# A new order of units in four engine programs of a GNN, LSTM and expert kernel

### What does this kernel compute?

```python
x = layernorm(x)                                  # [32, 256, 128]; the block's result is added to x
h = relu(einsum('ts,bsh->bth', adj, x @ Wg0 + bg0))
h = relu(einsum('ts,bsh->bth', adj, h @ Wg1 + bg1))
for p in 1, 2, 3, 4:                              # windows of p tokens
    last = lstm_last(Wih[p-1], Whh[p-1], ..., windows_of(h, p))
    h[:, p-1::p] = last                           # feeds the windows of the next p
x = x + h
# experts: layernorm again, top-1 of 32 by a router, 128 -> 32 -> 128
idx = argmax(xf @ router_w.T + router_b)
out = relu(relu(xf @ W1[idx] + b1[idx]) @ W2[idx] + b2[idx])
x = x + out
```

### Which lines change?

The four lists of `ORDER` are written in a new order. No unit is added or left out, no instruction or wait inside a unit is changed, and the DMA queue's own program is as it was.

```diff
@@ -157,24 +157,24 @@
 
 ORDER = {
     "PE":
-        "warm10 t0 gb wc t2 t1 u0 t3 u1 u2 y0 y1 y2 z0 u3 z2 z1 a0 a1 y3 X00 z3 X10 a2 a3 X20 X30 X40 X50 Et0 X41  "
-        "H41 Ex0 X51 El0 H51 Eo0 Ew00 Ew01 Eb00 Eb01 X60 Et1 Eb02 X61 H61 Eb03 Ex1 X62 El1 H62 Eq00 Eo1 Eq01 Eq02  "
-        "Eb10 X63 Eb11 X64 Et2 H64 Eb12 Eq03 X65 Ex2 H65 Eb13 El2 X66 H66 Eq10 Eo2 Eq11 Eq12 Eb20 Et3 Eq13 Eb21 Eq20  "
-        "Eb22 Ex3 Eq21 Eb23 El3 Ew31 Eq22 Ew30 Eo3 Eq23 Eb30 Eb31 Eb32 Eq30 Eb33 Eq31 Eq32 Eq33",
+        "warm10 t1 wc gb t0 t2 t3 u1 u0 u2 u3 y0 y1 z0 y2 a0 y3 z1 X00 a1 z2 z3 X10 a2 a3 X20 X30 X40 X50 Et0 X41 H41  "
+        "Ex0 X51 El0 H51 Ew01 Eo0 Ew00 Eb00 Eb01 X60 Et1 Eb02 X61 H61 Ex1 Eb03 X62 El1 H62 Eq00 Eo1 Eq01 Eb10 Eb11  "
+        "X63 Eq02 Et2 X64 H64 Eq03 Ex2 Eb12 X65 H65 El2 Eb13 X66 H66 Eo2 Eq10 Eq11 Eb20 Eb21 Et3 Eq12 Eq13 Eb22 Eb23  "
+        "Ex3 Eq20 Eq21 El3 Eq22 Ew31 Eq23 Eo3 Ew30 Eb30 Eb31 Eb32 Eb33 Eq30 Eq31 Eq32 Eq33",
     "ACT":
-        "load table t0 wc gb t1 t2 y0 t3 lw0 adj y1 y2 a0 ew0 ew1 a1 y3 ew2 G00 G10 a2 T00 T10 a3 lw1 G20 G30 T20  "
-        "T30 lw2 G40 hb0 T40 G50 eb hb1 T50 G41 Ex0 hb2 T41 hb3 lw3 G51 Eo0 T51 lw4 Em00 G60 T60 Em01 Em02 ew3 G61  "
-        "Ex1 T61 Em03 G62 Eo1 T62 Em10 G63 T63 G64 T64 Em11 Em12 Ex2 G65 Em13 T65 G66 Eo2 T66 Em20 Em21 Ex3 Em22  "
-        "Em23 Eo3 Em30 Em31 Em32 Em33",
+        "load table wc t1 t0 t2 gb t3 y0 adj lw0 y2 y1 a0 y3 G00 a1 T00 ew0 ew1 G10 a2 lw1 a3 T10 G20 G30 T20 T30 hb0  "
+        "G40 hb1 hb2 lw2 T40 G50 T50 eb hb3 Ex0 G41 T41 G51 ew2 Eo0 T51 lw3 Em00 G60 ew3 T60 Em01 Em02 G61 lw4 Ex1  "
+        "T61 Em03 G62 Eo1 T62 Em10 Em11 G63 T63 G64 Ex2 T64 G65 T65 Em12 Em13 G66 Eo2 T66 Em20 Em21 Ex3 Em22 Em23 Eo3  "
+        "Em30 Em31 Em32 Em33",
     "DVE":
-        "ls0 ls1 ls3 ls2 u0 u1 u2 z0 u3 z1 a0 z2 eb0 a1 eb1 eb2 z3 C00 C10 a2 K00 a3 K10 eb3 C20 C30 K20 K30 eb4 C40  "
-        "Es0 K40 C50 En0 b1 K50 C41 Ex0 K41 Ep0 Eg0 Ec0 Er0 Eh0 C51 L41 K51 L51 Em00 Es1 C60 K60 L60 Em01 En1 Em02  "
-        "C61 Ex1 K61 L61 Ep1 Eg1 Ec1 Er1 Eh1 C62 Em03 K62 L62 C63 Em10 K63 L63 Es2 C64 En2 K64 L64 Em11 Em12 Ex2 C65  "
-        "Ef0 Ep2 K65 L65 Eg2 Ec2 Er2 Eh2 C66 K66 L66 Em13 Es3 Ef1 Em20 En3 Em21 Ex3 Em22 Ep3 Eg3 Ec3 Er3 Eh3 Em23  "
+        "ls0 ls2 ls1 ls3 u0 u1 u2 u3 z0 a0 z1 C00 a1 K00 z2 z3 C10 a2 eb0 a3 eb1 eb2 K10 C20 C30 K20 K30 C40 Es0 K40  "
+        "eb3 eb4 C50 En0 K50 b1 Ex0 C41 Ep0 Eg0 K41 Ec0 Er0 Eh0 C51 L41 K51 L51 Em00 Es1 C60 K60 L60 En1 Em01 Em02  "
+        "C61 Ex1 K61 L61 Ep1 Eg1 Ec1 Em03 Er1 Eh1 C62 K62 L62 Em10 Em11 C63 Es2 K63 L63 En2 C64 Ex2 K64 L64 Ef0 C65  "
+        "Ep2 Eg2 K65 Ec2 L65 Er2 Eh2 Em12 C66 Em13 K66 L66 Em20 Es3 Em21 Ef1 En3 Ex3 Em22 Em23 Ep3 Eg3 Ec3 Er3 Eh3  "
         "Ef2 Em30 Em31 Em32 Em33 Ef3",
     "Pool":
-        "const0 lp0 lp1 const1 lp2 gbias lp3 mask lw0a lw0b ew0a ew0b ew1a ew1b ew2a ew2b e10 lw1a lw1b e20 e11 e12  "
-        "e13 lw2a lw2b p0 hb0 hb1 e21 hb2 e22 hb3 e23 e30 e31 lw3a lw3b p1 ew3a lw4a e4 ew3b lw4b p2 p3",
+        "const0 mask lp0 lp1 lp2 lp3 lw0a lw0b const1 gbias ew0a ew0b ew1a ew1b lw1a e10 e20 e11 e12 e13 hb0 hb1 hb2  "
+        "p0 lw1b lw2a hb3 e21 e22 e23 e30 e31 lw2b lw3a lw3b p1 ew2a ew2b ew3a lw4a e4 lw4b ew3b p2 p3",
 }
```

### What did one profiled run look like?

How to read it: one execution, slowest core, us unless ns; L and a number is a source line. 1 busy time by engine, 2 the same in 40 slices (tenths; PEclk the granted TensorE clock), 3 DMA queues, 4 the chain that set the end, 5 groups by cost and what they waited for, 6 DMA issues and landing times.

```text
span 90.5 us, 1758 instructions; the slowest of 8 cores (89.1 to 90.5 us)
## 1 busy us (share of the span) xinstructions
PE 83.3 (92%) x576; PEld 73.9 (82%) x576; DVE 62.4 (69%) x172; ACT 51.3 (57%) x125; POOL 35.4 (39%) x77
## 2 busy tenths in 40 slices
PE   4999999869949999889999999999999999999970
PEld 1358998668928888769999998999999989999960
DVE  1057635279975798995898895759998698484640
ACT  0514361499999996847785474547673622415410
POOL 7019990199997879057430006630000002000000
PEclk9999999999999999999999999999999999999999
DMA  0798998800000000000000000000001001000201
GB/s 0 186 340 184 325 304 300 295 33 0 0 4 7 0 0 0 0 0 7 0 0 0 0 0 0 7 0 0 0 0 58 0 11 58 0 0 0 65 0 58
DMA packets 2715, 5.07 MB, mean 56 GB/s; under 512 B 433, under 2 KB 1170, under 8 KB 2578
## 3 DMA queue, kind: packets, MB, share of 16 engines
q1 hardware_dynamic: 2416, 4.56, 16.5%
q10 hardware_dynamic: 290, 0.39, 1.5%
HBM read 4.43 MB, written 0.52 MB: 55 GB/s over the span
## 4 chain that ended last, share of the span: by engine, by line
PE 70%; DMA 14%; ACT 4%; SPq 3%; DVE 3%; issue 2%; DVEq 0%
DMA ew_raw<-in_expert_w 14%; PE bank L525 7%; PE bank L526 7%; PE bank L527 7%; PE bank L636 6%; PE bank L781 4%; PE bank L782 4%; PE bank L785 4%; PE bank L647 4%; PE bank L763 4%; PE bank L681 3%; PE bank L682 3%; PE bank L686 3%; PE bank L692 2%; PE bank L577 2%
## 5 line engine op out<-in xcount | busy, mean ns | idle before, releaser
L881 ACT ACTIVATE gact<-bank,gbias 128x256 f32<-128x256 f32 (+1 forms) x52 | 21.4, 493 | 10.8 <-PE bank L686 7.8
L901 ACT ACTIVATE hm_hi<-bank 128x512 fp32r<-128x512 f32 x16 | 9.2, 595 | 6.2 <-PE bank L527 5.5
L928 DVE SCALAR_TENSOR_TENSOR hm_lo<-bank,hm_hi 128x512 fp32r<-128x512 f32 x16 | 10.7, 685 | 1.6 <-ACT hm_hi L901 1.5
L449 POOL TENSOR_TENSOR x2T<-h_of_p,xT 128x64 f32<-128x64 f32 (+6 forms) x18 | 7.0, 413 | 12.2 <-DVE h_of_p L1029 12.2
L421 POOL TENSOR_TENSOR ve<-mv,eps 128x2 f32<-128x2 f32 x8 | 1.8, 227 | 20.6 <-DVE mv L937 20.6
L781 PE MATMUL bank<-hm_hi,ew_hi 128*128 128x256 f32 x32 | 8.9, 302 | 0.0
L525 PE MATMUL bank<-xn2T_hi,ew_hi 128*128 128x256 f32 x24 | 8.8, 365 | 0.0
L782 PE MATMUL bank<-hm_hi,ew_lo 128*128 128x256 f32 x32 | 8.2, 279 | 0.0
L887 ACT ACTIVATE tc<-cell 128x256 f32<-128x256 f32 (+1 forms) x15 | 6.4, 434 | 2.8 <-DVE cell L1003 2.1
L429 POOL TENSOR_TENSOR lw_lo<-lw_raw,lw_hi 128x256 fp32r<-128x256 f32 x10 | 7.9, 802 | 0.0
L636 PE MATMUL bank<-h_of_p,lw_whole 128*128 128x256 f32 x28 | 6.8, 382 | 1.2 <-DVE h_of_p L1029 1.2
(11 more groups left out here) (140 smaller groups left out, 240.1 us busy)
## 6 DMA issues: line engine op xcount, KB each, us to landing
lw_raw<-in_lstm_w SPq DMA_DIRECT2D x5, 256.0 KB, 11.5
ew_raw<-in_expert_w SPq DMA_DIRECT2D x1, 1040.0 KB, 12.8
x_nat<-in_x_nat SPq DMA_DIRECT2D x2, 256.0 KB, 4.8
lw_whole<-in_lstm_w SPq DMA_DIRECT2D x2, 256.0 KB, 7.4
xT<-in_xT SPq DMA_DIRECT2D x1, 512.0 KB, 9.3
out_x<-x_nat SPq DMA_DIRECT2D x4, 128.0 KB, 1.9
adj<-in_adjT ACTq DMA_DIRECT2D x1, 256.0 KB, 6.1
gw<-in_gnn_w ACTq DMA_DIRECT2D x1, 128.0 KB, 4.9
```

What stands on the lines that cost most here:

```text
L881: nc.scalar.activation(gact[:, BUFFER[k], q, 0:N], gate_ps(k, i, q), ACT.Tanh if q == G_ else ACT.Sigmoid, bias=gbias[:, b:b + 1]).then_in ...
L901: nc.scalar.activation(hm_hi[i % NHM][:, :], mid_bank(k, j)[:, :], ACT.Relu).then_inc(hm_hi_ready, 1)
L928: return nc.vector.scalar_tensor_tensor(out=dst, in0=src, scalar=0.0, in1=hi.bitcast(F32), op0=ALU.max, op1=ALU.subtract)
```

### What were the times without the change?

| what | value |
|---|---|
| time, median of 3 runs | 92.03 us (91.79 to 92.43) |
| span of the profiled execution, slowest core | 90.5 us (cores 89.1 to 90.5) |
| PE (TensorE matmul) busy | 83.3 us, 92% |
| DVE (VectorE) busy | 62.4 us, 69% |
| ACT (ScalarE) busy | 51.3 us, 57% |
| POOL (GpSimd) busy | 35.4 us, 39% |
| granted TensorE clock | 1.000, in one core 0.996 |

### What was expected?

The prediction took TensorE to bound the kernel, with only its idle time before 41 us to win. Its terms: 92.03 - 1.2 - 0.3 + 0.3 = 90.8 us, range 89.3 to 92.3 us.

### Faster or slower?

Slower: a run takes 1.7% more time than it did.

The changed kernel takes 93.72 us (median) against 91.91 us for the kernel before on the same chip: a ratio of 1.0174, 95% interval 1.0121 to 1.0226, so slower by about 1.7%. One of the changed kernel's four executions took 100.83 us, with two cores at a granted clock of 0.83; it is in the median, but the ratios here compare only executions that are free of this slower state (here 93.25, 93.29 and 94.15 us). The profiled execution took 93.29 us with a slowest span of 91.4 us (cores 90.6 to 91.4). The work is the same: TensorE busy 83.5 us against 83.3, VectorE 63.0 against 62.4, ScalarE 51.6 against 51.3, GpSimd 34.3 against 35.4.

A forecast was written before the change was run, and what follows sets the result against it.

The forecast's parts named there:

- From 41 us on a new order can move work but hardly shorten it.: TensorE's program after 41 us: no gap worth naming (11.00 us busy of 11.00), so reordering expert units hardly shortens it.
- The wait before z3 goes in full: minus 1.2 us.: TensorE's idle time before the last z unit: vanishes once ScalarE does y3's ReLU ahead of ew0, minus 1.2 us.
- Ew01 ahead of Eo0 covers the wait for the one-hot: minus 0.3 us: TensorE's idle time before Eo0: Ew01, now placed ahead, fills the wait for the one-hot, minus 0.3 us.
- the wait for X60's states may shrink a little: TensorE's 0.4 us wait before X60: may shrink as two GpSimd remainders move and ew2 leaves ScalarE's full stretch; counted nothing.
- The wait for the fourth batch's state stays or grows: plus 0.3 us.: TensorE's 1.2 us wait for the fourth batch's state: stays or grows a little, as ScalarE is full; plus 0.3 us.
- The way to the slower side that was named: Gates of streams 1 to 3 slip about a microsecond and TensorE awaits later GpSimd remainders: about 93.0 us.

### Why was the prediction wrong?

The prediction was 90.8 us, in a range of 89.3 to 92.3 us. Measured were 93.7 us against 91.9 us before, a ratio of 1.017 (1.012 to 1.023).

**The main cause.** In the new order GpSimd's weight remainders (subtractions with two inputs in SBUF, 128x256) run beside VectorE's instructions of the recurrent chain, which also have two inputs in SBUF, and one of the two engines then waits for the other. In the changed kernel four such VectorE instructions took 0.86, 1.03, 0.93 and 0.98 us, against 0.48, 0.51, 0.51 and 0.42 us before, and TensorE, which had no slack there, waited for their results: from X60 to H64 it took 1.7 us longer. With six of these GpSimd instructions cut to one column, all orders kept, the kernel took 91.65 us, a ratio of 0.997 (0.994 to 1.000) to the kernel before, and TensorE's stretches from X60 to H61, to H62 and to H64 were 4.44, 5.45 and 9.38 us, against 4.43, 5.39 and 9.39 us before the change. So 1.6 of the 1.7 us are gone although the new order stands. About 0.3 us more of the ratio's fall lie outside these stretches, and their cause stays open. With three of them cut it was 1.006 (1.003 to 1.010). Moving two of them late in the kernel before stretched the same two instructions to 1.05 and 0.93 us and made the stretch between the three-token stream's recurrent products 0.7 us longer, though the time of that run (1.002, 0.998 to 1.007) does not settle it alone.

The Trainium skill, "SBUF — State Buffer", section "Who interferes with whom", says that a VectorE instruction with two SBUF inputs contends with a GpSimd instruction that reads SBUF, that the ports which the two engines share are an exclusive lock, so that the order of issue decides who blocks, and that a VectorE instruction with at most one SBUF input does not contend outside its two-port modes. The traces agree: the stretched instructions have two SBUF inputs, while those with an input in a PSUM bank stayed at 0.68 us and, for a pair, 0.60 us beside GpSimd. And the same product of the four-token stream took 0.42 us in the kernel before, where it began 0.04 us ahead of GpSimd's subtraction and that one took 0.99 us; in the changed kernel it began 0.03 us behind and took 0.98 us itself. A subtraction stood beside that product before the change as well; a shift of a few hundredths of a us changed who paid.

**"From 41 us on a new order can move work but hardly shorten it."** That is true and was read the wrong way. TensorE 11.00 us busy in 11.00 us means nothing to win and everything to lose: each late state there is a wait. The prediction gave the last 50 us a term of zero, and they cost 1.7 us (0.27, 0.92 and 0.47 us on three stretches). This is the step that failed and made the kernel slower: without it the traces' sum below would be plus 0.2 us. The prediction saw that two of GpSimd's remainders move, took it as a possible help for X60, and counted nothing for it. The diff showed ew2a, ew2b and lw2b moved next to K60, and the trace of the kernel before showed the price: at 20.77 us in core 3, one VectorE product beside a GpSimd remainder took 1.02 us, where its like took 0.43 us a little later.

```profile
20.77 1.02 DVE L1029 TENSOR_TENSOR h_of_p<-gact,tc 128x256 f32<-128x256 f32 x1
...
22.04 0.43 DVE L1029 TENSOR_TENSOR h_of_p<-gact,tc 128x256 f32<-128x256 f32 x1
```

```profile
20.77 0.73 POOL L438 TENSOR_TENSOR ew_lo<-ew_raw,ew_hi 128x256 fp32r<-128x256 f32 x1
```

**"The wait before z3 goes in full: minus 1.2 us."** The mechanism was right: ScalarE no longer stands at the expert weights' DMA ahead of y3, and z3's wait is gone. The size was read from one core. In the kernel before that wait was 1.2 us in the slowest core, 1.1, 0.9, 0.5, 0.4 and 0.3 us in five others and not listed in two, as ScalarE could go on with the weights at 15.2 us in one core and at 17.0 us in another. The median of the eight is 0.45 us. The median gain was 0.5 us at the pair stream's second step (H41) and 0.6 us at the first router product (El0).

**"Ew01 ahead of Eo0 covers the wait for the one-hot: minus 0.3 us", and "the wait for X60's states may shrink a little".** Both failed: the waits became 0.6 and 1.0 us. The new ScalarE list has the rounding of the experts' normalized input and a state's rounding ahead of the pair stream's second gates, and its VectorE list has two bias splits ahead of C50. So TensorE's router product came 0.6 us earlier, but the pair stream's second gates came later (from 31.28 us in place of 30.10 us in one core), and the stretch from the router product to X60 grew from 5.43 to 6.30 us. With the old order of these few units put back in the changed kernel it was 5.54 us, X60 came 0.36 us earlier against the pair stream's second step, and the kernel took 92.70 us (1.009, 1.004 to 1.014).

**"The wait for the fourth batch's state stays or grows: plus 0.3 us."** It shrank from 1.2 us to 0.8 us in two pieces.

**The way to the slower side that was named** was a late remainder that TensorE itself waits for, giving 93.0 us. The time came near, the mechanism did not occur: none of TensorE's waits in the changed kernel is for a GpSimd remainder. GpSimd hurt through VectorE's instructions, not through its own results. ScalarE's early load was a real price, though: with ew2 put back early on both engines, the stretch from the first gates to the pair stream's second step grew by 0.75 us, which ate the 0.42 us won behind K60, and the kernel stayed at 1.018 (1.012 to 1.024).

The terms add up by the traces' medians over the cores, up to VectorE's last instruction: minus 0.62 us up to the first router product, plus 0.87 us to X60, plus 1.66 us to the four-token stream's first recurrent product (H64), minus 0.07 us after it, which is plus 1.84 us. The old order of the last 50 us under GpSimd's new list gave 1.006 (1.002 to 1.010). In its trace the stretch from H62 to H64 is back at 9.38 us, because the four-token product again began ahead of GpSimd; those from X60 to H62 stayed long (4.71 and 6.17 us). The rest of that run's gain was not assigned.

### What carries over to other kernels?

A list of GpSimd work that seems free because GpSimd idles is priced by the VectorE instructions that it meets: put GpSimd's two-input SBUF work beside VectorE's reads of PSUM, or where VectorE's result is not the next thing that TensorE waits for. Where the two meet, a start a few hundredths of a us earlier or later decides which of them is held up. Look in the trace of the kernel at hand for one VectorE form at two lengths. Where the bounding engine has no idle time, count what could come late, not only what could be saved. Take the size of a wait on a DMA from all cores, as the slowest core may be the one in which it is largest.

### What did the runs show of the hardware?

The lengths read as blocking by whole instructions, in which back-to-back GpSimd work takes turns with VectorE: over 2.84 us, three GpSimd subtractions that take 0.74 us each elsewhere took about 0.95 us each, and the two VectorE instructions among them 1.03 and 0.93 us in place of 0.51. Neither engine shows a wait; only the lengths tell.

GpSimd subtractions of the same kind over one column (128x1) took 0.31 us each in a group of three, and VectorE's instructions beside them kept 0.51 and 0.52 us. So what VectorE pays here is the length of the GpSimd instruction, not the fact that one was issued.
